# Three banks of sums over time on TensorE, and another split of the row sums

## What was changed

TensorE sums 24 rows over time instead of 16, in three PSUM banks, so GpSimd sums 32 instead of 40. Along W, GpSimd sums 36 rows instead of 28, and VectorE 4 instead of 12. The third bank for the sums over time is the one that held the transposed maxima (CTR); these now share bank 0 with TensorE's row sums (HSUM). For this, the transpose waits until ScalarE has read the row sums, and the next row sums wait until VectorE has read the transposed maxima.

```diff
-AROWS, PROWS = 16, 28
-TROWS = 16
+AROWS, PROWS = 16, 36
+TROWS = 24
 DFROM = AROWS + PROWS
...
-        HSUM, CTR, TSUM, SUMS, STAT, CONV = 0, 1, 2, 4, 5, 6
+        HSUM, CTR, TSUM, SUMS, STAT, CONV = 0, 0, 1, 4, 5, 6
...
-                            ins = nc.scalar.copy(dims(PLN, PL2 + r * PLANE2 + half * W // 2, (2 * W, 2), (W, 2), (2, ACROSS), (1, 2)),
-                                                 dims(PS[:, TSUM, :], r * W + half * 2, (512, 2), (QO * W, 2), (QO, ACROSS), (1, 2)))
+                            ins = nc.scalar.copy(dims(PLN, PL2 + r * PLANE2 + half * W // 2, (2 * W, TROWS * W // CH), (W, 2), (2, ACROSS), (1, 2)),
+                                                 dims(PS[:, TSUM, :], r * W + half * 2, (512, TROWS * W // CH), (QO * W, 2), (QO, ACROSS), (1, 2)))
...
                     if not (first and i == 0):
                         pe.wait_ge(summed, n)
+                    if lagged(i, 4, first, last) and (i - 4) % STEPS >= T:
+                        pe.wait_ge(cb_up, (b if i >= 4 else b - 1) * T + (i - 4) % T + 1)
                     for ch in range(HW // HB):
                         ins = nc.tensor.matmul(PS[:, HSUM, 0:HB], IDN, V[:, i % SLOTS, ch * HB:(ch + 1) * HB],
...
+                if not last:
+                    pe.wait_ge(summed, n + 1)
                 if lagged(i, 3, first, last) and (i - 3) % STEPS >= T:
...
                     nc.tensor.transpose(PS[0:NSQ, CTR, 0:P], CXM[:, t3 % 2, :], IDN).then_inc(cx_mm, 1)
                 if not last:
-                    pe.wait_ge(summed, n + 1)
                     if not (first and i == 0):
                         pe.wait_ge(sigma, n)
```

## What the kernel has to compute

```python
def _branch(x5, w, g, b, axis):
    y = jnp.moveaxis(x5, axis, 1)
    p = jnp.stack([y.max(axis=1), y.mean(axis=1)], axis=1)
    z = lax.conv_general_dilated(p, w, (1, 1, 1), [(1, 1)] * 3, ...)
    z = (z - mu) * lax.rsqrt(var + EPS) * g + b      # mu, var over all of z
    return x5 * jnp.moveaxis(jax.nn.sigmoid(z), 1, axis)
...
x5 = _gn(x).reshape(B, T, c, h, w_)
out = 0.25 * (branch over c + over T + over h + over w)
return x + out.reshape(bn, c, h, w_)
```

## Where the time went without the edit

| | |
|---|---|
| median of 3 runs | 3576.03 us (3575.99 to 3584.78) |
| the profiled execution | 3571.03 us |
| its span | 3569.2 us |
| TensorE (PE) busy | 3150.6 us (88%) |
| VectorE (DVE) busy | 2999.7 us (84%) |
| ScalarE (ACT) busy | 2152.7 us (60%) |
| GpSimd (POOL) busy | 1465.5 us (41%), first pass only |

### Profiler output for the unedited kernel

One profiled execution on the slowest core, in us unless ns is written; L12 is line 12 of the kernel. 1 busy time (PEld: TensorE's weight loads), 2 busy tenths in 40 slices (PEclk: granted clock), 3 DMA queues, 4 the chain that ended last, 5 costly groups with the idle time before them and its releaser, 6 DMA issues.

```text
span 3569.2 us, 51890 instructions
## 1 busy us (share of the span) xinstructions
PE 3150.6 (88%) x15076; PEld 1995.3 (56%) x15076; DVE 2999.7 (84%) x2610; ACT 2152.7 (60%) x6413; POOL 1465.5 (41%) x1271
## 2 busy tenths in 40 slices
PE   6788998999999998999999995488898988888888
PEld 4556766766766766766766752344444444444444
DVE  6999998998999998998998992377777777777776
ACT  4676776776776777767777760245444444544443
POOL 2697676776766766766766761000000000000000
PEclk8889999999999999999999997799999999999999
DMA  3266667666767667667767746479899999999998
GB/s 125 91 221 214 194 220 219 197 218 219 211 213 218 214 200 220 220 189 224 230 173 230 235 139 204 149 280 369 350 351 360 355 355 361 366 354 350 359 356 326
DMA packets 234135, 899.31 MB, mean 252 GB/s; under 512 B 80407, under 2 KB 144711, under 8 KB 178375
## 3 DMA queue, kind: packets, MB, share of 16 engines
q1 hardware_dynamic: 233847, 896.16, 72.9%
HBM read 575.64 MB, written 320.43 MB: 251 GB/s over the span
## 4 chain that ended last, share of the span: by engine, by line
POOL 29%; issue 23%; PE 18%; DVE 13%; ACT 7%; DMA 2%; SPq 1%; POOLq 1%; DVEq 0%; ACTq 0%
POOL S L660 9%; PE PS L1234 8%; PE PS L1237 8%; POOL S L673 6%; POOL S L669 5%; DVE S L1077 4%; ACT S L818 4%; ACT S L836 3%; POOL S L666 3%; POOL S L688 3%; POOL S L683 2%; DVE S L419 2%; DVE S L423 2%; PE PS L1126 1%; DVE S L1006 1%
## 5 line engine op out<-in xcount | busy, mean ns | idle before, releaser
L836 ACT ACTIVATE S<-PS,S 128x1344 f32<-128x1344 f32 (+1 forms) x384 | 455.6, 1221 | 664.3 <-PE PS L1237 660.8
L1126 PE MATMUL PS<-S 120*128 120x392 f32 (+3 forms) x2304 | 758.8, 482 | 90.3 <-DMA S<-p_d 90.3
L1151 PE MATMUL PS<-S 128*128 128x224 f32 x3584 | 753.2, 370 | 64.9 <-DMA S<-x 48.7
L1151 PEld LDWEIGHTS PS<-S 128*128 128x128 f32 x3584 | 709.4, 201 | 87.8 <-issue 48.9
L1234 PE MATMUL PS<-S 112*128 112x448 bf16 (+1 forms) x2688 | 678.3, 361 | 83.1 <-ACT S L836 82.3
L1077 DVE SCALAR_TENSOR_TENSOR S<-S 128x3136 f32<-128x3136 f32 x128 | 445.7, 3482 | 325.8 <-ACT S L836 325.8
L660 POOL TENSOR_TENSOR S<-S 128x2240 f32<-128x2240 f32 x96 | 476.4, 4963 | 498.4 <-DVE S L969 496.6
L1237 PE MATMUL PS<-S 128*128 128x448 bf16 x2688 | 671.5, 358 | 0.0
L1126 PEld LDWEIGHTS PS<-S 120*128 120x128 f32 x2304 | 440.4, 197 | 324.2 <-issue 319.3
L748 ACT ACTIVATE S<-S 128x56 bf16<-128x56 f32 x2048 | 484.6, 244 | 5.6 <-issue 5.6
L1234 PEld LDWEIGHTS PS<-S 112*128 112x128 bf16 (+1 forms) x2688 | 256.4, 99 | 332.6 <-ACT S L836 93.4
(11 more groups left out here) (111 smaller groups left out, 3153.6 us busy)
## 6 DMA issues: line engine op xcount, KB each, us to landing
S<-x SPq DMA_DIRECT2D x256, 1568.0 KB, 9.1
out<-S SPq DMA_DIRECT2D x128, 1568.0 KB, 6.3
S<-p_d SPq DMA_DIRECT2D x768, 122.5 KB
p_d<-S SPq DMA_DIRECT2D x16, 3360.0 KB, 11.0
S<-p_d SPq DMA_DIRECT2D x192, 140.0 KB
z_d<-S SPq DMA_DIRECT2D x128, 196.0 KB, 9.1
S<-z_d SPq DMA_DIRECT2D x16, 1568.0 KB, 11.1
p_d<-S SPq DMA_DIRECT2D x16, 1344.0 KB, 14.1
```

The source lines that it names most:

```text
L836: nc.scalar.activation(AB[:, j % 2, 3 * CH * gr:3 * CH * gr + nb * CH].rearrange("p (n c) -> p n c", c=CH), PS[:, bank:bank + nb, 0:CH], A ...
L1126: last = nc.tensor.matmul(dst, band_[:, tap, :], src, start=(number == 0), stop=(number == TAPS - 1), skip_group_check=True)
L1151: ins = nc.tensor.matmul(PS[:, HSUM, 0:HB], IDN, V[:, i % SLOTS, ch * HB:(ch + 1) * HB], start=(ch == 0), stop=(ch == HW // HB - 1))
```

## Expected

The prediction took TensorE, at about 16.1 us a step above VectorE's 15.4 us, to bound the first pass. About 100 us more work into some 60 us of gaps made about 40 us slower; it forecast 3610 us, range 3555 to 3665 us.

## On the chip

New time over old: 1.0132, so slower.

The changed kernel took 3628.51 us (median of 4 runs, 3621.06 to 3630.48) where the kernel before took 3579.2 us beside it: a ratio of 1.0132, 95% interval 1.0111 to 1.0154. It is slower by about 49 us. The profiled execution took 3630.48 us, its span is 3628.7 us.

The account below looks back on a forecast made before the run.

Parts of the forecast that it names:

- TensorE's added matmuls: First pass, TensorE: the third bank adds 0.82 us a step, 105 us in all, raising its step from 15.3 to about 16.1 us.
- The gaps: TensorE's idle time in the first pass, 138 us in 2000 us: some 60 us usable, part of the waits at batch borders remains.
- The two terms: First pass, TensorE: about 100 us more work set against some 60 us of usable gaps, giving about 40 us slower.
- VectorE's gain: First pass, row sums over four rows instead of 12: 0.4 us less in each of 128 steps, at most 50 us.
- The forecast alternative: First pass: TensorE fills its gaps, clock stays full, VectorE's 0.4 us a step comes through: about 3535 us; faster had 0.22.
- The shared bank: Row sums follow VectorE's reduction in half of the steps: 2.9 and 1.2 us of TensorE's lead lost, most of it hidden.
- waits for VectorE anyway: GpSimd, first pass: about 1.0 us less a step over time, the same again for 36 rows; it waits for VectorE anyway.

## Afterwards

### Why the prediction was right on the time, and where a step of it failed

The prediction was 3610 us, within 3555 to 3665 us, slower at 0.64; measured were 3628.5 us.

**The main cause: TensorE's added matmuls, as forecast.** Two more matmul instructions of 448 columns in each step, for the third block of sums over time, make TensorE the engine that paces the first pass. The prediction put them at 0.82 us a step and 105 us in all. They measured 0.75 us a step and 96 us (six instructions in 2.52 us instead of four in 1.77), and 90 us more busy time from 60 us to the start of the last tile's work. With this work alone put into the kernel before, it took 3628.0 us, 51 us or 1.47% more; with seven eighths of it alone taken out of the changed kernel, that took 3574.75 us, and the whole loss was gone.

**The gaps.** The prediction let about 100 us of work meet some 60 us of usable idle time, and so came to 40 us. This is the term that was most mis-sized: TensorE's idle time fell by 39.6 us (153.4 to 113.8 us). Its waits for loads of x fell from 48.7 to 25.7 us: 13 short ones (13.3 us) went, as TensorE is no longer early, and the six at the borders between batches shrank from 35.4 to 25.7 us. The waits for the stored planes, also at the borders, fell from 46.7 to 36.3 us. Some others fell and rose by smaller amounts. So about half of the usable idle time lay at the borders, which gave up about a quarter of their waits. 90.0 - 39.6 is the 50.4 us by which that stretch grew. The two terms missed by 10 and 20 us, partly against each other. That they did so was luck, and the forecast of 3610 us stood 34 us above the 3576 us of the kernel before, 6 us under its own sum of 40 us. The mechanism and the direction were not luck.

**VectorE's gain.** Forecast were 0.4 us a step, at most 50 us. The instructions shortened by 0.47 us a step, and VectorE's busy time fell by 50 us. None of it reached the time: with the eight rows along W moved back from GpSimd to VectorE, the changed kernel took 3627.6 us, the same. In the kernel before, leaving these rows out gave 26 us, so VectorE was the leading engine there. The forecast alternative, 3535 us by this gain, needed an engine with room under it, and TensorE has none. (Its own figures, 0.4 us in 128 steps off 3576 us, give 3525 us.)

**The shared bank.** The transposed maxima and TensorE's row sums now take turns in one bank. The prediction said that the new wait takes 2.9 and 1.2 us of TensorE's lead in two steps, and that most is hidden. Alone in the kernel before the shared bank cost 0.57%, about 20 us, with waits of up to 3.4 us. In the changed kernel TensorE waited 3.3 us for it in the whole pass, since it comes late by itself.

**The step that failed: GpSimd.** The prediction said of GpSimd's changed shares that it "waits for VectorE anyway", as if its idle time were room. For the change itself the work balanced: 0.96 us less over time (4.95 to 3.99 us), about 0.9 us more along W, and no loss of time by GpSimd was found. The idle time is no room, though. When GpSimd took the eight rows along W but kept its 40 rows over time, about 0.9 us more work a step, the kernel took 3630.2 us, 53 us more than before (ratio 1.0163), although VectorE had less to do. With the same eight rows taken from VectorE and given to no engine it was 26 us faster, so the loss came with GpSimd's work. GpSimd's three small sums took 7.18 us in one round instead of 2.45 while VectorE ran instructions with two operands, 5.15 instead of 2.42 us in the mean of the pass. What the fewer rows over time are for is thus to keep GpSimd within the free stretch; the third block on TensorE is what pays for it, and it costs more than the relief of VectorE is worth. Even so GpSimd's busy time rose from 1465.5 to 1605.4 us in the changed kernel with balanced work: its one instruction of 56 columns, 0.39 us when undisturbed, took 2.22 us in the mean instead of 0.97 us. It falls into VectorE's two-operand stretch more often, which costs nothing there because TensorE paces the pass.

How the costs share out was not shown in every part: the costs of the parts taken alone (added matmuls 51, shared bank 20, new division along W 53 us) do not add up to the 49 us of all together. The likely reason, that each of them acts on another leading engine, is argued from the waits and was not tested for pairs of parts.

### What to carry to other kernels

When two engines are busy 96% and 93% of a stage, moving work from the first onto the second can only give back the small difference; add the moved time to the second engine's busy time, and count as usable in full only the short idle times that come from being early (here 13.3 us of waits for loads), and of those at borders between batches a part (here about a quarter of 82 us). Before giving GpSimd more, measure not its idle share but the stretch between VectorE's two-operand instructions, and fit its whole round into it (here about 10 us in a round of 16.3 us). A wait that a shared bank brings is dear on an engine that runs ahead and cheap on one that is late, so price it in the changed kernel's order and not in the old one.

### What the runs showed of the hardware

GpSimd and VectorE did not slow each other in proportion. A GpSimd instruction that met VectorE's two-operand instructions waited for most or all of one or more of them (0.39 to 5.36 us for 56 columns), while beside VectorE's reductions with one input it ran at full speed (4.95 us for 2240 columns, in the kernel before as well as with GpSimd's work overfull). Each could hold the other: VectorE's 3136-column maximum took 4.00 instead of 3.42 us when a sum of GpSimd had got in before it. Who gets in between two of VectorE's instructions is not settled: a sum of 252 columns waited for one of them, that of 56 columns for three in a row. Such a wait is counted as busy time: GpSimd's busy time rose from 1465.5 to 1942.0 us with some 115 us of added work.

TensorE's granted clock did not suffer from more work: between 100 and 500 us it was 0.94 after and 0.92 before, over the stretch from 60 us to the last tile 0.97 and 0.96.
